# A recommendation tower on one core: an earlier split, filler matmuls, groups loaded by GpSimd, and new plans

## The diff under test

In the first chunk ScalarE now makes the split of pair 0's second step ahead of the copy of x0, which stands between the two parts of that split; SyncE issues the store. TensorE runs 7 and 6 pairs of 512-column filler matmuls on both sides of pair 0's first transposes. Eight instead of four of the spread steps that ScalarE copies out stand behind tiles of phase (1, 0). Nine x0b groups of later chunks are loaded by indirect DMAs that GpSimd issues, and x0_dram is a tensor for each chunk and pair. All plans are new: in the first phase GpSimd's one product moves from tile 10 to tile 14, behind 8 instead of 4 further gathers; 39 products instead of 37 are made by GpSimd.

```diff
-WARM = 28
+WARM, WARM_WIDE = 28, (7, 6)
 GATHERS_FIRST = 9
-X_POOL_AT = 6
+X_POOL_AT = 7
 FIRST = Plan(None, phases=[(1, 0), (2, 0), (1, 1), (2, 1)],
-            pool_tiles={(1, 0): (10,), (2, 0): (11,), (1, 1): (3, 4, 8), (2, 1): (10,)},
-            gathers={(1, 0): (4,), (2, 0): (19,), (1, 1): (0, 0, 0), (2, 1): (17,)},
+            pool_tiles={(1, 0): (14,), (2, 0): (13,), (1, 1): (3, 4, 9, 12, 14), (2, 1): (14,)},
+            gathers={(1, 0): (8,), (2, 0): (15,), (1, 1): (0, 0, 0, 0, 0), (2, 1): (17,)},
...
-FILL = [(((1, 0), 6), 1, 8)]
-SPREAD_LATER = [(6, ((1, 0), 0)), (7, ((1, 0), 2)), (8, ((1, 0), 3)), (9, ((1, 0), 3))]
-PAIR1_X0 = ((1, 0), 4)
-PAIR1_SPLIT = [((1, 0), 2), ((1, 0), 10), ((2, 0), 0)]
+FILL = [(((1, 0), 14), 1, 5)]
+SPREAD_LATER = [(2, ((1, 0), 0)), (3, ((1, 0), 0)), (4, ((1, 0), 2)), (5, ((1, 0), 2)), (6, ((1, 0), 3)), (7, ((1, 0), 3)), (8, ((1, 0), 4)), (9, ((1, 0), 4))]
+PAIR1_X0 = ((1, 0), 3)
+PAIR1_SPLIT = [((1, 0), 5), ((2, 0), 0), ((2, 0), 0)]
 SECOND = Plan(FIRST, phases=[(1, 0), (1, 1), (2, 0), (2, 1)],
-            pool_tiles={(1, 0): (14,), (1, 1): (1, 5, 6, 11, 14), (2, 0): (4, 7, 8), (2, 1): (0, 12)},
+            pool_tiles={(1, 0): (10, 14), (1, 1): (12, 13), (2, 0): (1, 2, 7, 13), (2, 1): (5, 8)},
...
+            loads={(2, 1): [(12, 0, 7), (15, 0, 6)]})
 THIRD = Plan(SECOND, phases=[(1, 0), (1, 1), (2, 0), (2, 1)],
-            pool_tiles={(1, 0): (5,), (1, 1): (6, 9, 11, 12), (2, 0): (1, 3, 4, 9, 10), (2, 1): (6,)},
+            pool_tiles={(1, 0): (11,), (1, 1): (8, 9, 14), (2, 0): (0, 3, 7, 8, 11, 14), (2, 1): (1,)},
...
+            loads={(1, 0): [(13, 1, 5), (14, 1, 6)], (2, 0): [(14, 0, 3)], (2, 1): [(5, 0, 6), (8, 0, 5), (10, 1, 4), (12, 1, 2)]})
 LAST = Plan(THIRD, phases=[(1, 0), (1, 1), (2, 0), (2, 1)],
-            pool_tiles={(1, 0): (2,), (1, 1): (7, 9), (2, 0): (2, 4, 7, 10, 14), (2, 1): (5,)},
+            pool_tiles={(1, 0): (11,), (1, 1): (4, 8, 9), (2, 0): (1, 2, 7, 11), (2, 1): (2, 6)},
...
+            def load(c, p, g):
+                used, at = PLANS[c - 1], ((2, p), TG * g + TG - 1)
+                pool.wait_ge(x0_stored[p], 16 * (c + 2))
+                pool.wait_ge(z_v_made, used.vector_after(*at))
+                if used.pool_after(*at):
+                    pool.wait_ge(z_g_made, used.pool_after(*at))
+                pool.indirect_dma_start(x0b[:, p, TG * g:TG * (g + 1), :].rearrange("p t n -> p (t n)"), None,
+                                        x0_dram[c][p].rearrange("(g t) n -> g (t n)", t=TG),
+                                        bass.IndirectOffsetOnAxis(group_ids[:, g:g + 1], 0)).then_inc(x0b_gathered[p][g], 16)
...
                 for k, made in ((0, part0_done), (1, part1_done)):
                     if k == 1:
+                        if before_part1:
+                            before_part1()
                         act.wait_ge(rest1_done, step + 1)
...
-            for i in range(2):
-                first_parts(i, 0, *STEPS[i:i + 2])
-                if i == 0:
-                    store_first(0)
+            first_parts(0, 0, *STEPS[0:2])
+            first_parts(1, 0, *STEPS[1:3], before_part1=lambda: copy_x0_first(0))
...
+            for _ in range(WARM_WIDE[0]):
+                by_halves(acc[:, 0, :], ident, wide)
             turn_x0_first(0)
+            for _ in range(WARM_WIDE[1]):
+                by_halves(acc[:, 0, :], ident, wide)
             turn_first_pair(0)
...
-            for i in range(2, 6):
+            for i in range(2, 2 * (SPREAD - SPREAD_V) - len(SPREAD_LATER)):
                 spread_first(i, True)
```

More of the change, by code:

```diff
@@ L43, with __init__ @@
 class Plan:
-    def __init__(self, before, phases, pool_tiles, gathers, l0_pair1, x0, split, turn, l0_pair0, sums):
+    def __init__(self, before, phases, pool_tiles, gathers, l0_pair1, x0, split, turn, l0_pair0, sums, loads=None):
         self.phases, self.pool_tiles = phases, pool_tiles
@@ L51, in __init__ @@
         self.sums = sums
+        self.loads = loads or {}
         self.vector, self.pool = {}, {}
@@ L65, in place, with loaded_by_pool @@
         return NT * self.phases.index(at[0]) + at[1]
+    def loaded_by_pool(self, p, own):
+        return [g for ph, at in self.loads.items() for _, q, g in at if (q, ph == (1, 0)) == (p, own)]
     def by_pool(self, ph, t):
@@ L80 @@
 SHARED = [(0, 0), (1, 0), (1, 1)]
-WARM = 28
+WARM, WARM_WIDE = 28, (7, 6)
 GATHERS_FIRST = 9
-X_POOL_AT = 6
+X_POOL_AT = 7
 STEPS = (0, 11, M // 2)
 FIRST = Plan(None, phases=[(1, 0), (2, 0), (1, 1), (2, 1)],
-            pool_tiles={(1, 0): (10,), (2, 0): (11,), (1, 1): (3, 4, 8), (2, 1): (10,)},
-            gathers={(1, 0): (4,), (2, 0): (19,), (1, 1): (0, 0, 0), (2, 1): (17,)},
[L88 to L91, removed]
+            pool_tiles={(1, 0): (14,), (2, 0): (13,), (1, 1): (3, 4, 9, 12, 14), (2, 1): (14,)},
+            gathers={(1, 0): (8,), (2, 0): (15,), (1, 1): (0, 0, 0, 0, 0), (2, 1): (17,)},
+            l0_pair1=[((2, 0), 3), ((2, 0), 5), ((2, 0), 7), ((2, 0), 8), ((2, 0), 9), ((2, 0), 10)],
+            x0=((1, 1), 0), split=[((1, 1), 8), ((1, 1), 15)], turn=((2, 1), 0),
+            l0_pair0=[((2, 1), 1), ((2, 1), 1), ((2, 1), 1), ((2, 1), 6), ((2, 1), 8), ((2, 1), 10)],
+            sums={((1, 0), 7): (0, 0), ((2, 0), 8): (1, 0), ((1, 1), 15): (0, 1), ((1, 1), 9): (2, 0), ((2, 1), 11): (1, 1)},
+            loads={})
@@ L104 @@
-            sums={((1, 0), 14): (0, 0), ((1, 1), 7): (0, 1), ((2, 1), 0): (1, 0), ((2, 1), 7): (1, 1), ((2, 1), 9): (2, 0)})
-THIRD = Plan(SECOND, phases=[(1, 0), (1, 1), (2, 0), (2, 1)],
-            pool_tiles={(1, 0): (5,), (1, 1): (6, 9, 11, 12), (2, 0): (1, 3, 4, 9, 10), (2, 1): (6,)},
[L107 to L111, removed]
+            pool_tiles={(1, 0): (10, 14), (1, 1): (12, 13), (2, 0): (1, 2, 7, 13), (2, 1): (5, 8)},
@@ new lines @@
+            gathers={(1, 0): (7, 0), (1, 1): (8, 0), (2, 0): (0, 0, 0, 5), (2, 1): (2, 0)},
+            l0_pair1=[((1, 0), 2), ((1, 0), 4), ((1, 0), 4), ((1, 0), 5), ((1, 0), 8), ((1, 0), 8)],
+            x0=((1, 1), 5), split=[((2, 0), 4), ((2, 0), 6)], turn=((2, 0), 12),
+            l0_pair0=[((2, 1), 0), ((2, 1), 2), ((2, 1), 6), ((2, 1), 8), ((2, 1), 8), ((2, 1), 12)],
+            sums={((1, 0), 15): (0, 0), ((1, 1), 14): (0, 1), ((2, 0), 15): (1, 0), ((2, 1), 10): (1, 1), ((2, 1), 11): (2, 0)},
@@ new lines @@
+            loads={(2, 1): [(12, 0, 7), (15, 0, 6)]})
+THIRD = Plan(SECOND, phases=[(1, 0), (1, 1), (2, 0), (2, 1)],
+            pool_tiles={(1, 0): (11,), (1, 1): (8, 9, 14), (2, 0): (0, 3, 7, 8, 11, 14), (2, 1): (1,)},
+            gathers={(1, 0): (22,), (1, 1): (3, 0, 0), (2, 0): (0, 0, 0, 0, 0, 0), (2, 1): (0,)},
+            l0_pair1=[((1, 0), 2), ((1, 0), 3), ((1, 0), 3), ((1, 0), 8), ((1, 0), 10), ((1, 0), 10)],
+            x0=((1, 1), 10), split=[((2, 0), 3), ((2, 0), 11)], turn=((2, 0), 11),
+            l0_pair0=[((2, 1), 2), ((2, 1), 3), ((2, 1), 3), ((2, 1), 5), ((2, 1), 8), ((2, 1), 8)],
+            sums={((1, 0), 13): (0, 0), ((2, 0), 8): (0, 1), ((2, 1), 1): (1, 0), ((2, 1), 2): (1, 1), ((2, 1), 12): (2, 0)},
+            loads={(1, 0): [(13, 1, 5), (14, 1, 6)], (2, 0): [(14, 0, 3)], (2, 1): [(5, 0, 6), (8, 0, 5), (10, 1, 4), (12, 1, 2)]})
@@ L112 @@
 LAST = Plan(THIRD, phases=[(1, 0), (1, 1), (2, 0), (2, 1)],
-            pool_tiles={(1, 0): (2,), (1, 1): (7, 9), (2, 0): (2, 4, 7, 10, 14), (2, 1): (5,)},
+            pool_tiles={(1, 0): (11,), (1, 1): (4, 8, 9), (2, 0): (1, 2, 7, 11), (2, 1): (2, 6)},
             gathers={},
-            l0_pair1=[((1, 0), 1), ((1, 0), 5), ((1, 0), 6), ((1, 0), 7), ((1, 0), 10), ((1, 0), 10)],
+            l0_pair1=[((1, 0), 0), ((1, 0), 6), ((1, 0), 7), ((1, 0), 7), ((1, 0), 8), ((1, 0), 8)],
             x0=None, split=[], turn=None,
@@ L117 @@
             l0_pair0=[],
-            sums={((1, 0), 0): (0, 0), ((1, 1), 8): (0, 1), ((2, 1), 5): (1, 0), ((2, 1), 4): (1, 1), ((2, 1), 6): (2, 0)})
+            sums={((1, 0), 11): (0, 0), ((1, 1), 3): (0, 1), ((2, 1), 3): (1, 0), ((2, 1), 4): (1, 1), ((2, 1), 9): (2, 0)},
+            loads={})
 PLANS = [FIRST, SECOND, THIRD, LAST]
-SUM_BEFORE = ((1, 0), 5)
+SUM_BEFORE = ((1, 0), 10)
 AN = 2 * NT0
 PIECES = ((0, B - P), (B - P, B - K), (B - K, B))
-PIECE_FOLD = [((1, 1), 3), ((2, 1), 4)]
-PIECE_HIDDEN1 = [[((2, 0), 12), ((2, 0), 12), ((2, 0), 12), ((2, 0), 12)], [((2, 1), 5), ((2, 1), 7), ((2, 1), 7), ((2, 1), 8)]]
@@ L126 @@
-PIECE_HIDDEN2 = [[((2, 0), 13), ((2, 0), 15), ((2, 0), 15), ((2, 0), 15)], [((2, 1), 9), ((2, 1), 11), ((2, 1), 14), ((2, 1), 14)]]
-PIECE_Y = [((2, 1), 0), ((2, 1), 15)]
+PIECE_FOLD = [((1, 1), 9), ((2, 1), 4)]
+PIECE_HIDDEN1 = [[((2, 0), 10), ((2, 0), 10), ((2, 0), 10), ((2, 0), 10)], [((2, 1), 4), ((2, 1), 6), ((2, 1), 7), ((2, 1), 9)]]
+PIECE_HIDDEN2 = [[((2, 0), 12), ((2, 0), 14), ((2, 1), 0), ((2, 1), 1)], [((2, 1), 12), ((2, 1), 12), ((2, 1), 13), ((2, 1), 13)]]
+PIECE_Y = [((2, 1), 2), ((2, 1), 15)]
@@ L144, in sem @@
```

(56 more changed lines are left out.)

## The computation

```python
e = jnp.stack([tbl_f[ids[:, f]] for f in range(32)], axis=1)     # (512, 32, 16)
xk, outs = e, []
for W in (W0, W1, W2):                                           # (32, 32 or 64, 64)
    xk = relu(einsum('bmd,bhd,mhk->bkd', e, xk, W))
    outs.append(sum(xk, axis=2))
h = concatenate(outs + [dense_ctx], axis=1)                      # (512, 208)
y = relu(relu(h @ W_top1 + b_top1) @ W_top2 + b_top2) @ W_top3
```

## Baseline

| what | before |
|---|---|
| median of 3 runs | 372.98 us |
| the profiled execution, and its span | 373.61 us, 371.7 us |
| busy: TensorE, VectorE, GpSimd, ScalarE | 322.7, 305.6, 210.5, 168.3 us |
| the chain that ended last: TensorE, DMA, GpSimd, VectorE | 44%, 18%, 15%, 12% |
| VectorE product of a tile (L741) | 219 of them, mean 1216 ns |
| GpSimd product of a tile (L366) | 37 of them, mean 2423 ns |
| HBM read | 67.10 MB |

### Profiler output for the unedited kernel

One profiled execution on the slowest core, in us unless ns is written; L12 is line 12 of the kernel. 1 busy time (PEld: TensorE's weight loads), 2 busy tenths in 40 slices (PEclk: granted clock), 3 DMA queues, 4 the chain that ended last, 5 costly groups with the idle time before them and its releaser, 6 DMA issues.

```text
span 371.7 us, 4776 instructions
## 1 busy us (share of the span) xinstructions
PE 322.7 (87%) x1738; PEld 118.5 (32%) x1738; DVE 305.6 (82%) x290; ACT 168.3 (45%) x262; POOL 210.5 (57%) x169
## 2 busy tenths in 40 slices
PE   0045797799897999999999999889999999999995
PEld 0032232233232333332333333223333334233444
DVE  0921889598699997999999899899989999983961
ACT  0325572364526383660652848318445382621122
POOL 3777778775577878477487878788002036370000
PEclk9995989889999999999999999999999999999996
DMA  8607917999399999974999999759999997000000
GB/s 155 85 6 229 250 17 217 251 239 224 108 268 293 270 250 250 269 190 128 304 262 245 255 241 240 180 148 295 264 256 255 265 263 188 4 0 2 0 2 0
DMA packets 24668, 68.46 MB, mean 184 GB/s; under 512 B 12835, under 2 KB 16677, under 8 KB 16901
## 3 DMA queue, kind: packets, MB, share of 16 engines
q1 hardware_dynamic: 11524, 63.03, 64.9%
q10 hardware_dynamic: 9024, 4.09, 5.3%
q0 software_dynamic: 4096, 1.06, 2.3%
HBM read 67.10 MB, written 1.05 MB: 183 GB/s over the span
## 4 chain that ended last, share of the span: by engine, by line
PE 44%; DMA 18%; POOL 15%; DVE 12%; issue 8%; SPq 2%; ACT 1%; DVEq 0%; POOLq 0%; ACTq 0%
PE acc L844 36%; DMA x0b<-x_dram 18%; DVE z_v L741 10%; POOL x_pool L373 8%; PE q_ps L795 4%; POOL z_g L366 4%; POOL rows L349 3%; PE x_ps L795 2%; SPq L306 1%; DVE half_sums L671 1%; DMA ids_first<-ids 1%; PE q_ps L912 1%; ACT relu_out L480 0%; ACT x_ps L462 0%; PE q_ps L881 0%
## 5 line engine op out<-in xcount | busy, mean ns | idle before, releaser
L741 DVE TENSOR_TENSOR z_v<-x_ps,x0b 128x1024 f32<-128x1024 f32 x219 | 252.2, 1216 | 19.2 <-PE acc L844 13.9
L844 PE MATMUL acc<-z_v,w_sb 128*64 128x512 f32 x896 | 216.7, 605 | 7.3 <-DVE z_v L741 6.7
L366 POOL TENSOR_TENSOR z_g<-x_pool,x0b 128x1024 f32<-128x1024 f32 x37 | 88.9, 2423 | 73.3 <-ACT x_pool L487 54.0
L349 POOL DMA_INDIRECT rows<-table,ids_all x96 | 90.8, 946 | 33.9 <-issue 27.4
L844 PEld LDWEIGHTS acc<-z_v,w_sb 128*64 128x64 f32 x896 | 64.3, 139 | 128.7 <-issue 88.9
L462 ACT ACTIVATE x_ps<-acc 64x512 f32<-64x512 f32 x58 | 33.1, 570 | 56.5 <-PE acc L844 55.9
L844 PE MATMUL acc<-z_g,w_sb 128*64 128x512 f32 x148 | 39.6, 605 | 5.9 <-POOL z_g L366 5.9
L487 ACT ACTIVATE x_pool<-relu_out 64x512 f32<-64x512 f32 x64 | 40.2, 628 | 1.1
L373 POOL DMA_INDIRECT x_pool<-table,ids_first x32 | 30.5, 954 | 13.9 <-issue 9.4
L844 PE MATMUL acc<-z_a,w_sb 128*64 128x512 f32 x140 | 35.0, 592 | 0.0
L458 ACT ACTIVATE z_a<-x_ps 128x1024 f32<-128x1024 f32 x21 | 21.5, 1025 | 25.0 <-PE acc L844 21.3
(11 more groups left out here) (78 smaller groups left out, 146.4 us busy)
## 6 DMA issues: line engine op xcount, KB each, us to landing
x0b<-x_dram SPq DMA_DIRECT2D x60, 512.0 KB, 17.7
x0b<-x_dram SPq DMA_DIRECT2D x120, 256.0 KB, 20.1
rows<-table,ids_all POOLq DMA_INDIRECT x96
w_sb<-w ACTq DMA_DIRECT2D x8, 128.0 KB, 5.0
x_dram<-x_t ACTq DMA_DIRECT2D x6, 128.0 KB, 2.2
x_pool<-table,ids_first POOLq DMA_INDIRECT x32, 4.1
parts<-w_top ACTq DMA_DIRECT2D x1, 512.0 KB, 25.3
x0b<-w ACTq DMA_DIRECT2D x1, 256.0 KB, 4.6
```

The lines of the kernel that those rows point to most:

```text
L349: pool.indirect_dma_start(rows[:, f, :], None, table, bass.IndirectOffsetOnAxis(ids_all[:, c, f:f + 1], 0)).then_inc(gathered, 16)
L366: pool.tensor_tensor(z_g[:, k % RING_G, :], x_pool[:, p, :], x0b[:, p, t, :], ALU.mult).then_inc(z_g_made, 1)
L741: dve.tensor_tensor(z_v[:, k % RING_V, :], x_ps[:, p, :], x0b[:, p, t, :], ALU.mult).then_inc(z_v_made, 1)
L844: last = pe.matmul(acc[grp * K:(grp + 1) * K, p, :], w, z[:, grp * GRP:(grp + 1) * GRP], start=start, stop=stop)
```

## Timing with the edit

Run time went up by 0.56%.

The change made the kernel slightly slower: the ratio of its time to that of the kernel before is 1.0056, with a 95% interval from 1.0032 to 1.0079, some 2 us. Its median over 22 runs is 376.59 us (374.87 to 382.81). The ratio leaves disturbed runs out; the kernel before has more of them, so its plain median over as many runs is 377.95 us, above that of the changed kernel. The profiled execution took 378.22 us, with a span of 376.4 us against 371.7 us before.

The account below looks back on a forecast made before the run. The prediction took GpSimd's row of gathers to bound the start and TensorE later, with VectorE and DMA close behind; 373.0 + 0 (start) - 3.8 (middle) = 369.2 us, range 364.5 to 374.

Parts of the forecast that it names:

- Start: about zero: Start up to the end of phase (1, 0): no net change, 0 us, as TensorE just waits longer at tile 14.
- The end of (1, 0): First chunk: GpSimd's product ends near 68.6 us, two TensorE tiles take 2.4 us, phase ends at 71.0 against 70.7 us.
- The slower case that I named: TensorE waits some 7 us at tile 14, half clock +2 us, late GpSimd products +2 us: 377 us; over 1% slower: 0.16.
- The first gain: Start: ScalarE's part of the second split ahead of the store gives about 2.1 us; fillers bring the warm clock earlier.
- The middle: From 110 and 200 us on: two more GpSimd products and nine gathered groups save 3.8 of TensorE's 4.9 us idle.

## Review

### Why the prediction was wrong

I forecast 369.2 us, 1% faster; measured was 0.56% slower (interval 0.32% to 0.79%), with a median of 376.59 us, outside the range of 364.5 to 374. **The main cause is the new plan of the first chunk.** With that plan alone put back and all else of the change kept, the kernel took 372.65 us, 3.9 us less than with it, and its ratio to the kernel before was 0.9951 (0.9903 to 1.0) instead of 1.0056.

- **"Start: about zero" is the step that failed.** I priced the first chunk only up to the end of phase (1, 0) and took it as level; by the end of that chunk the profiled changed kernel was 5.7 us behind. The change also moves the turn from tile 9 of (1, 1) to tile 0 of (2, 1), and the first spreads of the next layer 0 behind a tile (lines of the plan that the diff above leaves out); I gave neither a price. ScalarE's 1.94 us copy then stood ahead of the eviction, TensorE, which had ended (1, 1) 0.4 us earlier than before, paused 4.61 us instead of 2.02 and went on at half clock, and (2, 1) took 25.0 us instead of 21.4. Moving the split and turn alone to the late place in the kernel before slowed it by 0.76% (0.25% to 1.28%). Putting the turn and the spreads back in the changed kernel made (2, 1) 21.5 us long, but that kernel still took 379.81 us: the border explains the lag at the end of the chunk, while which moves of the chunk's plan cost the time at the end is open.
- **The end of (1, 0) was not level either.** I had four more gathers move GpSimd's product from 61.17 to 66.2 us (it began at 66.62), and two tiles left for 2.4 us. They took 3.4 us, at half clock, and (1, 0) ended 1.7 us later. Part of that is scatter: the old start and plan of this phase ended it at 72.17 and 73.34 us in two kernels, the new one between 72.88 and 74.09 in four. The slower case that I named, a wait at tile 14 and then half clock, is what came here; the wait was 2.85 us and not 7. That its total of 377 us lies near the measured median is luck, as it has nothing of the border, where the chunk lost most; and its other half, GpSimd's products pushed back by the nine issues, did not come: TensorE's waits for them from 75 us on fell from 3.3 to 1.8 us. Putting that product back to tile 10 gave a median of 375.04 us.
- **The first gain was real but had no way to the end.** Splitting ahead of the store gave its 2 us, and with the fillers the granted clock rose from 0.74 to 0.91 between 20 and 40 us; layer 0 of the first pair ended 2.1 us earlier. In five other kernels with the same start that clock was 1.00 and layer 0 ended 3.3 to 3.9 us earlier. GpSimd's row of gathers took it all back at tile 14, as I had argued; with the product at tile 10, (1, 0) ended at 70.74 us, 1.4 us earlier than before.
- **The middle: the sign was right, the size not.** I took 3.8 us from fewer waits, out of idle times of 2.2 and 2.6 us that I put down to GpSimd's products and late groups. That was wrong for the first: 2.02 of the 2.2 us were the pause at the border of (1, 1) and (2, 1), in which TensorE waits for VectorE's first product behind the eviction. The new plan more than doubled it, and the idle time from 110 us on rose to 5.3 us. Of the 2.6 us from 200 us on, two waits for GpSimd's products were 1.51 and 0.84, and that idle time fell to 0.4. The gathered groups are worth more than 3.8 us inside these plans: without them the kernel took 386.48 us, about 10 us more. But from the end of chunk 0 to the end of the kernel the lag only fell from 5.7 to 4.8 us, and with the first chunk's plan put back all the rest of the change, the start included, was worth 0.49% (0 to 0.97%), some 1.8 us.

The parts don't add up: turn put back alone, 379.48 us; turn and spreads, 379.81 us; the whole chunk, 372.65 us. In the profile of the first of these, VectorE waited 5.0 us for a gathered group in chunk 2. Why a border put back alone gains nothing at the end, while the whole chunk put back does, is not settled. GpSimd's five products in (1, 1) make VectorE's first split step longer (2.09 us instead of 1.07), but TensorE ended that phase no later for it: with the turn inside it in both, it took 18.1 us with five products and 17.8 with three. Five products were not tried by themselves.

The Trainium skill's page "DMA: Bandwidth & Descriptors", section "Issuing engines are not separate DMA queues", says that DMAs of all issuing engines run on the same 16 DMA engines, and that issuing from several saves only the sequencer's time. By that rule alone the gathered groups would have brought almost nothing; the runs show more, with 288 instead of 256 GB/s from 262 to 300 us at DMA shares of 1.01 and 1.02. As a gathered group is also one DMA where SyncE issues three, these runs do not tell the issuing engine from the shape of the transfer.

### What to carry to other kernels

Price every job that a plan moves to a border between phases: there each engine waits for the one before, so what ScalarE does ahead of the eviction is paid there, as with its 1.94 us copy, and TensorE's pause can be paid again in the clock, as behind the pause of 4.61 us. Keep work for TensorE that needs nothing of the phase just ended, and put it in that pause. When a large change of plans comes out level, put whole stages of it back rather than single moves: here the moves at the border alone gained nothing at the end, and the stage gained 1%. Take the end of a phase from the engine that sets the pace: an eviction that the plan lets wait marks the plan, and not the progress.

### What the runs showed of the hardware that was not expected

**Gathered groups cost the DMA engines less for each byte.** In the changed kernel the SyncE queue moved 53.85 MB in 54.3% of the engines' time, 1.01% for each MB. The GpSimd queue holds 10.49 MB in 10.6%; less the row gathers, 1.06 MB in 2.3% before, that is 9.43 MB in 8.3%, 0.88% for each MB. Whether the queue or the shape of the transfer makes it was not tried: a gathered group is one DMA, a group of SyncE's is three.

**VectorE's subtraction of two SBUF operands takes twice as long beside GpSimd's products.** In the kernel before, GpSimd had a gap at the first split step for chunk 1 (timeline):

```profile
95.36 4.70 POOL L366 TENSOR_TENSOR z_g<-x_pool,x0b 128x1024 f32<-128x1024 f32 x2 [5.79 <-ACT x_pool L487]
...
100.78 1.07 DVE L659 TENSOR_TENSOR rows<-rows,parts 128x512 f32<-128x512 f32 x1
...
101.89 2.38 POOL L366 TENSOR_TENSOR z_g<-x_pool,x0b 128x1024 f32<-128x1024 f32 x1 [1.83 <-PE acc L844]
```

In the changed kernel GpSimd's products cover it:

```profile
97.97 12.66 POOL L416 TENSOR_TENSOR z_g<-x_pool,x0b 128x1024 f32<-128x1024 f32 x5 [7.95 <-ACT x_pool L536]
...
101.52 2.09 DVE L708 TENSOR_TENSOR rows<-rows,parts 128x512 f32<-128x512 f32 x1
```

The same step took 2.09 us instead of 1.07. VectorE's tile products, which read one operand from PSUM, did not change over the whole run: 1214 ns in the mean against 1216. The Trainium skill's page "SBUF — State Buffer", section "Who interferes with whom", states that a VectorE instruction with two SBUF inputs contends with a GpSimd one that reads SBUF, and one with at most one SBUF input outside the two-port modes does not; these rows agree.
